# Output projection by seven half-size products in place of eight, with the combinations of attention's output on GpSimd and seven adds onto x1 on VectorE

**Profile.** How to read it: one execution, slowest core, us unless ns; L and a number is a source line. 1 busy time by engine, 2 the same in 40 slices (tenths; PEclk the granted TensorE clock), 3 DMA queues, 4 the chain that set the end, 5 groups by cost and what they waited for, 6 DMA issues and landing times.

```text
span 2857.8 us, 57645 instructions; the slowest of 8 cores (2847.2 to 2857.8 us)
## 1 busy us (share of the span) xinstructions
PE 2740.8 (96%) x18322; PEld 1527.4 (53%) x18322; DVE 1539.8 (54%) x3097; ACT 1217.6 (43%) x2117; POOL 554.8 (19%) x307
## 2 busy tenths in 40 slices
PE   4999999999999999968999999999889999999999
PEld 2666666667777777633444444444334444444444
DVE  6666666556666666664655455555533333333333
ACT  2777777776777777633444444444300000000000
POOL 2111111003444444441000000000121111111111
PEclk9999999999999999989999999999989999999999
DMA  9655555466767677687262444255744544444443
GB/s 206 181 148 147 144 146 144 97 145 186 212 218 210 212 226 222 179 186 160 89 147 85 116 118 119 89 130 129 173 178 174 176 173 171 170 171 172 173 171 126
DMA packets 349503, 458.63 MB, mean 160 GB/s; under 512 B 210320, under 2 KB 282272, under 8 KB 336928
## 3 DMA queue, kind: packets, MB, share of 16 engines
q1 hardware_dynamic: 327552, 395.41, 46.9%
q0 software_dynamic: 12448, 25.97, 6.1%
q10 hardware_dynamic: 9216, 33.56, 2.9%
HBM read 249.64 MB, written 180.36 MB: 150 GB/s over the span
## 4 chain that ended last, share of the span: by engine, by line
PE 92%; DMA 3%; DVE 2%; issue 1%; ACT 1%; POOL 1%; SPq 0%; DVEq 0%; ACTq 0%; POOLq 0%
PE pc L1286 22%; PE pc L1222 13%; PE pc L1325 12%; PE pc L1333 11%; PE pc L1240 7%; PE pc L1214 6%; PE pf L1139 4%; PE pf L1095 4%; PE pa L1333 4%; PE pa L1286 4%; PE pa L1159 2%; PE pa L1115 2%; DMA hscr<-arena 2%; DMA arena<-x 1%; ACT arena L517 1%
## 5 line engine op out<-in xcount | busy, mean ns | idle before, releaser
L517 ACT ACTIVATE arena<-pf 128x512 bf16<-128x512 f32 x1024 | 602.7, 597 | 264.3 <-PE pf L1139 147.7
L1286 PE MATMUL pc<-arena 128*128 128x512 bf16 x3072 | 688.4, 380 | 21.5 <-DVE arena L956 18.9
L1286 PEld LDWEIGHTS pc<-arena 128*128 128x128 bf16 x3072 | 300.9, 98 | 388.3 <-issue 30.3
L1222 PE MATMUL pc<-arena 128*128 128x256 bf16 x3584 | 464.2, 273 | 32.8 <-DMA arena<-arena 30.3
L1222 PEld LDWEIGHTS pc<-arena 128*128 128x128 bf16 x3584 | 349.8, 98 | 98.0 <-issue 34.5
L1047 DVE SCALAR_TENSOR_TENSOR arena<-pc,arena 128x512 f32<-128x512 f32 x192 | 132.8, 692 | 432.8 <-PE pc L1325 268.1
L1325 PE MATMUL pc<-arena 128*128 128x512 bf16 x1536 | 344.3, 381 | 15.3 <-DVE arena L1000 14.3
L1333 PE MATMUL pc<-arena 128*128 128x512 bf16 x1536 | 342.4, 379 | 3.0 <-DMA arena<-w,idxw 2.5
L962 DVE SCALAR_TENSOR_TENSOR arena<-pc,arena 128x512 bf16<-128x512 f32 x256 | 176.9, 691 | 282.2 <-ACT arena L602 162.2
L1480 POOL TENSOR_TENSOR arena<-arena,ctxT 128x1024 f32<-128x1024 f32 x64 | 150.2, 2367 | 611.5 <-DMA arena<-x1scr 611.5
L1240 PE MATMUL pc<-arena 128*128 128x512 bf16 x1024 | 265.6, 379 | 0.8 <-DMA arena<-arena 0.4
(11 more groups left out here) (101 smaller groups left out, 2837.1 us busy)
## 6 DMA issues: line engine op xcount, KB each, us to landing
arena<-x SPq DMA_DIRECT2D x64, 1024.0 KB, 6.3
hscr<-arena SPq DMA_DIRECT2D x128, 512.0 KB, 3.1
arena<-hscr SPq DMA_DIRECT2D x64, 1024.0 KB, 5.4
x1scr<-arena SPq DMA_DIRECT2D x32, 1024.0 KB, 4.5
arena<-x1scr SPq DMA_DIRECT2D x32, 1024.0 KB, 9.5
out<-arena ACTq DMA_DIRECT2D x64, 512.0 KB, 4.6
xqscr<-arena SPq DMA_DIRECT2D x16, 1792.0 KB, 7.4
arena<-xqscr SPq DMA_DIRECT2D x16, 1792.0 KB, 10.5
```

The costliest lines, as they stand in the source:

```text
L517: act.activation(qk[f % 4][:, h * 512:h * 512 + 512], PF[:, h * 512:h * 512 + 512], AF.Exp).then_inc(s_exp, 1)
L1222: i_m = pe.matmul(bank[:, jj * 256:(jj + 1) * 256], wt[:, dc, c:c + 128], xt[:, dc, :], start=(first and dc == 0 and jj == 0), stop=(dc == ...
L1286: i_m = pe.matmul(bank, wt[:, dc, :], mv[:, dc, :], start=(first and dc == 0), stop=(dc == 3), skip_group_check=True)
```

**Timings so far.**

- time, median of 3 runs: 2860.71 us (2857.14 to 2861.9)
- profiled execution, its own time: 2859.34 us
- span in the profile, slowest core: 2857.8 us (all cores 2847.2 to 2857.8)
- busy over the span: PE 96%, VectorE 54%, ScalarE 43%, GpSimd 19%
- 680 to 1150 us (five stretches): PE busy 469.6 of 470 us, VectorE 321.1, ScalarE 342.1, GpSimd 221.9
- output projection's matmuls (L1240): 1024, the first at 659.6 us, the last at 1239.7 us
- granted clock, mean of the cores: 0.989 to 0.99

**Task.**

```python
x = x + attn(layernorm(x))        # 16 heads of 64, 256 features, linear attention
x = x + ffn(layernorm(x))         # top-1 expert of 8 for the whole sequence, 1024 -> 4096 -> 1024

# attn:
q_prime = exp(einsum('bnhd,df->bnhf', q, wq_feat)); k_prime = exp(einsum('bnhd,df->bnhf', k, wk_feat))
D_inv = 1.0 / (einsum('bnhf,bhf->bnh', q_prime, k_prime.sum(axis=1)) + 1e-06)
context = einsum('bnhf,bnhd->bhfd', k_prime, v)
out = einsum('bnhf,bhfd,bnh->bnhd', q_prime, context, D_inv)
return out.reshape(b, n, H * DH) @ Wproj + bproj
```

**Modification.** The output projection of 256 tokens is seen as a 2x2 block product (tokens by halves of the inner dimension, times halves of Wproj). Before, it was four 128x512 outputs of eight matmuls each; now it is seven products of four matmuls each, on sums and differences of the blocks, 28 matmuls in place of 32. The combinations of Wproj are made once by VectorE in iteration T = 34, those of attention's transposed output by GpSimd, four operations for each u. Products 1, 6, 7 and 4 accumulate one on the other in one PSUM bank; in another product 2 stands alone, and then 3 accumulates on 5; VectorE adds the bank onto x1 after each of the seven (four adds before). The first token half of x1 is complete only after product 3, so its statistics are taken in i = 0 of the next iteration (i = 3 before), and the normalisation on ScalarE moves from steps 4, 5, 8, 9 to 6, 7, 10, 11. The waits of other queues on the adds and products count seven for each u in place of four.

```diff
@@ -125,6 +125,11 @@
     attk = [bvw(102400 + 4096 * i, 128, 2048) for i in range(2)]
     attT = [bvw(110592 + 4096 * i, 128, 2048).rearrange("p (c t) -> p c t", t=256)
             for i in range(2)]
+
+
+    as2, as3, as4 = [[bvw(133376 + 3072 * i + 1024 * j, 128, 512)
+                      .rearrange("p (c t) -> p c t", t=128) for i in range(2)]
+                     for j in range(3)]
...
-    PLAN_P = [(0, 0, 4), (0, 4, 8), None, None, (1, 0, 4), (1, 4, 8), None, None,
-              (2, 0, 4), (2, 4, 6), None, (2, 6, 8), (3, 0, 4), (3, 4, 8), None, None]
+    PLAN_P = [1, 2, None, None, 6, 5, None, None, 7, None, None, None, 4, 3, None, None]
     T_END = 2 * NG + NH + 4
...
                 if 37 <= T and T - 37 < NH:
                     L = NH + T - 37
-                    if k == 1:
+                    if k == 4:
                         ln_rstd(L)
-                    if k in (4, 5, 8, 9):
-                        if k == 4 and L >= NH + 2:
+                    if k in (6, 7, 10, 11):
+                        if k == 6 and L >= NH + 2:
                             act.wait_ge(s_yst[L % 2], 16 * ((L - NH) // 2))
                             act.wait_ge(s_ysum, 2 * (L - NH - 1))
-                        if k == 4 and L < NH + 2:
+                        if k == 6 and L < NH + 2:
                             act.wait_ge(s_tx[L % 2], 16 * (NH // 2))
-                        apply_y(L, xB[(L - NH) % 4], k - 4 if k < 8 else k - 6)
+                        apply_y(L, xB[(L - NH) % 4], k - 6 if k < 8 else k - 8)
...
-        def residual(u, r):
-            t, half = r // 2, r % 2
-            n = 4 * u + r
+
+
+        ADDS = {1: (0, 0, 0), 2: (0, 0, 1), 6: (0, 1, 0), 5: (1, 1, 0), 7: (1, 1, 4),
+                4: (1, 0, 0), 3: (0, 1, 3)}
+        NTH = {n: i + 1 for i, n in enumerate((1, 2, 6, 5, 7, 4, 3))}
+
+        def residual(u, n):
+            t, half, before = ADDS[n]
             dst = xB[u % 4][:, t * D + half * 512:t * D + half * 512 + 512]
-            dve.wait_ge(s_pj, n + 1)
-            dve.wait_ge(s_bp, 2 * u + t + 1)
-            dve.scalar_tensor_tensor(dst, (CX if half == 0 else CY)[1], 1.0, dst,
+            dve.wait_ge(s_pj, 7 * u + NTH[n])
+            if before:
+                dve.wait_ge(s_res, 7 * u + before)
+            else:
+                dve.wait_ge(s_bp, 2 * u + t + 1)
+            dve.scalar_tensor_tensor(dst, (CX if n in (1, 6, 7, 4) else CY)[1], 1.0, dst,
                                      ALU.mult, ALU.add).then_inc(s_res, 1)
+
+        c_wp = {}
+
+        def wcombine_p(step):
+
+            W = WB
+            if step == 0:
+                dve.wait_ge(s_wp, 16)
+                c_wp[0] = mark(dve.tensor_tensor(W["s3"], W["22"], W["21"], ALU.subtract))
+            elif step == 1:
+                dve.wait_ge(s_d, c_wp[0])
+                c_wp[1] = mark(dve.tensor_tensor(W["21"], W["21"], W["11"], ALU.subtract))
+            elif step == 2:
+                dve.wait_ge(s_d, c_wp[1])
+                c_wp[2] = mark(dve.tensor_tensor(W["s2"], W["22"], W["21"], ALU.subtract))
+            else:
+                dve.wait_ge(s_d, c_wp[2])
+                dve.tensor_tensor(W["s4"], W["12"], W["s2"], ALU.subtract).then_inc(s_wpc, 1)
...
-                if i == 1 and 37 <= T < 37 + NH:
-                    ln_nmr(NH + T - 37)
-                if proj and i in (3, 7):
+                if T == 2 * NG + 2 and i % 2 == 1:
+                    wcombine_p(i // 2)
+                if 37 <= T < 37 + NH:
+                    L = NH + T - 37
+                    if i == 0:
+                        dve.wait_ge(s_res, 7 * (T - 36))
+                        bn(L, xB[(T - 37) % 4], 0)
+                        bn(L, xB[(T - 37) % 4], 1)
+                        aggr(L, 0)
+                    if i == 2:
+                        ln_nmr(L)
+                if proj and i == 7:
                     L = NH + u_p
-                    dve.wait_ge(s_res, 4 * u_p + (2 if i == 3 else 4))
-                    for q in ((0, 1) if i == 3 else (2, 3)):
-                        bn(L, xB[u_p % 4], q)
-                    aggr(L, 0 if i == 3 else 1)
+                    dve.wait_ge(s_res, 7 * u_p + 6)
+                    bn(L, xB[u_p % 4], 2)
+                    bn(L, xB[u_p % 4], 3)
+                    aggr(L, 1)
...
-                if proj and i in (0, 2, 5, 6):
-                    residual(u_p, {0: 0, 2: 1, 5: 2, 6: 3}[i])
+                if proj:
+                    for n in {0: (1, 2), 2: (6, 5), 4: (7,), 6: (4, 3)}.get(i, ()):
+                        residual(u_p, n)
...
-        def outproj(u, r, lo, hi):
-            t, half = r // 2, r % 2
-            n = 4 * u + r
-            if r == 0 and lo == 0:
+        def outproj(u, n):
+            A = {1: attT[u % 2][:, 0:4, 0:128], 2: attT[u % 2][:, 4:8, 0:128], 6: as2[u % 2],
+                 5: attT[u % 2][:, 0:4, 128:256], 7: as3[u % 2],
+                 4: attT[u % 2][:, 4:8, 128:256], 3: as4[u % 2]}[n]
+            B = WB[{1: "11", 2: "12", 6: "s2", 5: "21", 7: "s3", 4: "s4", 3: "22"}[n]]
+            if n == 1:
                 pe.wait_ge(s_ta[u % 2], 16 * (u // 2 + 1))
-            if n < 2 and lo == 0:
-                pe.wait_ge(s_wp, 16)
-                pe.wait_ge(s_c21[1], 2 * NG)
-                pe.wait_ge(s_c12[1], 2 * NG)
-            elif lo == 0:
-                pe.wait_ge(s_res, n - 1)
-            for dc in range(lo, hi):
-                i_p = pe.matmul((CX if half == 0 else CY)[1],
-                                attT[u % 2][:, dc, t * 128:(t + 1) * 128],
-                                WB["raw"][:, dc, half * 512:(half + 1) * 512],
-                                start=(dc == 0), stop=(dc == 7), skip_group_check=True)
-            if hi == 8:
-                i_p.then_inc(s_pj, 1)
+                if u == 0:
+                    pe.wait_ge(s_wp, 16)
+                    pe.wait_ge(s_c21[1], 2 * NG)
+                    pe.wait_ge(s_c12[1], 2 * NG)
+                else:
+                    pe.wait_ge(s_res, 7 * u - 1)
+            elif n == 2:
+                if u > 0:
+                    pe.wait_ge(s_res, 7 * u)
+            elif n == 6:
+                if u == 0:
+                    pe.wait_ge(s_wpc, 1)
+                pe.wait_ge(s_ac, 4 * u + 3)
+                pe.wait_ge(s_res, 7 * u + 1)
+            elif n == 3:
+                pe.wait_ge(s_ac, 4 * u + 4)
+                pe.wait_ge(s_res, 7 * u + 4)
+            else:
+                pe.wait_ge(s_res, 7 * u + {5: 2, 7: 3, 4: 5}[n])
+            for dc in range(4):
+                i_p = pe.matmul((CX if n in (1, 6, 7, 4) else CY)[1], A[:, dc, :], B[:, dc, :],
+                                start=(n in (1, 2, 5) and dc == 0), stop=(dc == 3),
+                                skip_group_check=True)
+            i_p.then_inc(s_pj, 1)
...
+        def att_combine(u):
+            a11, a12 = attT[u % 2][:, 0:4, 0:128], attT[u % 2][:, 4:8, 0:128]
+            a21, a22 = attT[u % 2][:, 0:4, 128:256], attT[u % 2][:, 4:8, 128:256]
+            pool.wait_ge(s_ta[u % 2], 16 * (u // 2 + 1))
+            pool.tensor_tensor(as3[u % 2], a11, a21, ALU.subtract).then_inc(s_ac, 1)
+            pool.wait_ge(s_ac, 4 * u + 1)
+            pool.tensor_tensor(a21, a21, a22, ALU.add).then_inc(s_ac, 1)
+            pool.wait_ge(s_ac, 4 * u + 2)
+            pool.tensor_tensor(as2[u % 2], a21, a11, ALU.subtract).then_inc(s_ac, 1)
+            pool.wait_ge(s_ac, 4 * u + 3)
+            pool.tensor_tensor(as4[u % 2], a12, as2[u % 2], ALU.subtract).then_inc(s_ac, 1)
+
         pool.wait_ge(s_ctxf, 8)
         pool.memset(ysum, 0.0).then_inc(s_ms, 1)
         pool.memset(onesf, 1.0).then_inc(s_ms, 1)
@@ -1444,6 +1511,7 @@
         for T in range(35, T_END + 1):
             if T - 35 < NH:
                 preadd(T - 35)
+                att_combine(T - 35)
```

More of the change, by code:

```diff
@@ L209, in build_program @@
     s_ta = [sem(f"s_att_transposed{i}") for i in range(2)]
+    s_ac = sem("s_att_combined")
+    s_wpc = sem("s_wp_combined")
     s_pj = sem("s_outproj")
@@ L370, in tpa @@
             if u >= 2:
-                sp.wait_ge(s_pj, 4 * (u - 1))
+                sp.wait_ge(s_pj, 7 * (u - 1))
             sp.dma_start_transpose(out=attT[u % 2].rearrange("p c (t k) -> p (c t) k", k=128),
@@ L375, in x1_store @@
         def x1_store(u):
-            sp.wait_ge(s_res, 4 * (u + 1))
+            sp.wait_ge(s_res, 7 * (u + 1))
             sp.dma_start(out=tok(x1_scr, u, 256), in_=subs(xB[u % 4])
@@ L1259, in pe_prog @@
                 if 0 <= T - 36 < NH and PLAN_P[k] is not None:
-                    outproj(T - 36, *PLAN_P[k])
+                    outproj(T - 36, PLAN_P[k])
                 if k % 2 == 1:
@@ L1280, in pe_prog @@
         pe.wait_ge(s_idx, 1)
-        pe.wait_ge(s_res, 4 * NH)
+        pe.wait_ge(s_res, 7 * NH)
         pe.wait_ge(s_qt, NH * 4)
```

**Predicted.** The prediction took the loop through VectorE's quotients and TensorE's attention to bound the iteration. It summed 45 us for 27 iterations, 8 us for exponentials and 5 us for combinations and the stage's end: 58 us slower, 2918 us, range 2893 to 2942.

**Effect.** Run time went up by 2.5%.

The changed kernel took 2934.54 us (median of 5, 2928.89 to 3338.04) against 2858.26 us (2855.94 to 2861.9) before: a ratio of 1.0253, with a 95% interval of 1.0239 to 1.0268, by which it is some 72 us slower. The highest times come from executions in which one die was granted a lower TensorE clock; the ratios leave them out, the medians do not. The span of the profiled execution is 2928.6 us, 70.8 us more than before.

What follows compares the result with a forecast made beforehand.

Steps and rivals of the forecast that it cites:

- The main mechanism: VectorE between the quotients of steps 13 and 1: already packed, it gets about 2.1 us more, and step 3's attention waits.
- the one-off costs: Weight combinations and the longer chain of adds and statistics at the stage's end: about 5 us added.
- the loop through VectorE: Attention and projection stage: quotients and the attention products waiting for them form a path of 18.8 us, long as the iteration.
- The prediction's iteration: Iterations with projection chains: 20.5 us, about 1.65 us more, in 27 of them, plus 0.3 us for delayed exponentials.
- the 27 us of matmuls: Four 128x512 matmuls fewer per iteration, 0.86 us; step 9's two gain 0.43 us, step 11's two give way to quotient latency.
- The second add and the statistics: VectorE between the quotients of steps 13 and 1: add 0.68 us, statistics 2 x 0.69 us, aggregate some 0.1 us.
- ScalarE's normalisation beside the snapshots: ScalarE in steps 6, 7, 10 and 11: normalisation delays the exponentials by 0.3 us an iteration, 8 us in all.
- The rival on the other side: VectorE absorbs the work in its idle 30%, TensorE stays the bound, 2839 us; chance of faster 0.07.

**Why the prediction was right.**

Forecast were 2918 us (2893 to 2942) and slower with a chance of 0.90; measured were 2934.54 us, and by the ratio 72 us more than before where 58 were forecast. The main mechanism, a VectorE stretch with no room for the added work, held in the runs. Two steps did not: the one-off costs outside the steady iterations were far too small, and the path that was to show the loop through VectorE as the bound does not show it.

- **The main cause.** In each iteration VectorE takes four quotients, and TensorE's next attention product waits for each. The change put the statistics of x1's first token half, and a second add, ahead of the quotient of step 1, in the one stretch in which VectorE already had no room. That stretch grew from 5.04 to 6.94 us, and the iteration from 18.83 to 20.80 us. The prediction's iteration was 1.65 + 0.3 = 1.95 us longer; measured are 1.97, which over 27 iterations is 53 us of the 72. Two runs show that the statistics' place is the larger part: with only the statistics taken behind that quotient the iteration fell to 19.32 us and the ratio to the kernel before from 1.0253 to 1.0086, and the old kernel, with its eight products and with only the new places of statistics and normalisation, became 44 us slower (ratio 1.0153, 1.0095 to 1.0211), its iteration 20.58 us.
- **The step that failed in the mechanism: the loop of 18.8 us as the bound.** The prediction added up a path through quotients and attention products, found it as long as the iteration, and took it for the bound in place of a TensorE that showed 469.6 us busy of 470. But 11.7 of its 18.8 us, from the attention of step 3 to that of step 13, are TensorE's own work in order, so the path is as long as the iteration whatever sets the iteration. It also ends in a quotient put at 1096.04 where the trace has it at 1096.23. In the kernel before TensorE waited for nothing between 700 and 1100 us. What made the forecast come out is how close the loop was behind it: VectorE was busy without a pause from the quotient of step 13 to that of step 1, and between the end of the division's multiply and the next attention product lay 0.45 us at step 3 and 0.25 us at step 11, where 0.25 us is the least that any run shows. That is 0.2 us of room and none.
- **Where the 27 us of matmuls went.** Forecast was that of the four matmuls saved in an iteration two would count and two would not. Measured: the stretch with step 9 fell from 4.41 to 3.99 us, 0.42 where 0.43 was forecast. The stretch with step 11 came only to 4.66 us, from 4.70, once the normalisation was spread out: there a wait for the quotient takes the place of the two matmuls. With statistics and normalisation both placed later in the iteration, where the engines have room, TensorE waited 0.3 us for it in each iteration. That iteration was 18.80 us, as before and not 0.86 us less: 0.43 us were gained in the stretch with step 9, and the second add took 0.39 of them back in the stretch from 13 to 1.
- **The second add and the statistics.** The sum had 0.68 + 1.48 us, about 2.1. Statistics with their aggregate cost 1.50 us (6.54 against 5.04, in the old kernel with the new places), the second add 0.40 and not 0.68 more (6.94 against 6.54). The statistics were right, the add was too high by 0.28. The statistics of the second token half start 0.79 us behind the start of the single add before (1093.16 - 1092.37) and 1.19 us behind that of the first of two adds now (1096.85 - 1095.66): they wait for the last but one of the seven adds only, so the second add fills a part of that wait.
- **ScalarE's normalisation beside the snapshots.** Estimated at 0.3 us; the stretch from 9 to 13 grew by 0.51 us, and with the pieces in steps 6, 8, 12 and 14 it was 4.66 us again. So it costs about 0.5 us. This miss and that of the second add cancel, and the close sum for the iteration, 1.95 against 1.97 us, is partly luck.
- **The step that was mis-sized: the one-off costs.** For the weight combinations and the longer chain of adds and statistics at the stage's end the sum had 5 us. By the traces of the slowest cores they are 4.5 and 1.8 us in the two iterations without q projection, 9.6 us from there to the feed-forward stage, and some 2 us in single iterations, about 18 us. What lies ahead of the first store of x1 (2.4 us more) and in the feed-forward stages (2.8 us less) is within the spread of the cores. The prediction counted the added work at the ends, but not that the waits grow there and that the granted clock then falls: in the iteration where the q projection has ended, TensorE waited 3.27 us for the quotient. Over the 3.2 us from then on the granted clock was 0.55, half speed (1.2 of 2.4 GHz) for most of it, and four 128x512 matmuls took 1.91 us where four usually took 1.02; over the same iteration of the kernel before it was 1.00.
- **GpSimd.** The prediction left it out of the sum. Without its combinations the iteration was 20.77 us against 20.80. It was right to leave it out of the steady iteration, and not quite elsewhere: a small VectorE operation was at times held by GpSimd's other sums, as the last section shows.

The Trainium skill, "PSUM — Partial Sum Buffer", section "Engine vs sequencer instructions", states that the queues of ScalarE, VectorE and GpSimd are strictly first in, first out, and that matmuls start and complete in program order. The traces agree: the quotient of step 1 started 2.61 us after its attention was issued, behind statistics that nothing yet waited for, and in the 1.43 us that TensorE then waited ahead of the attention of step 3 it started none of the matmuls behind it.

The rival on the other side, VectorE absorbing the work in its idle 30% and a gain to 2839 us, would have needed that idle time to lie in the right stretch. It lay in the others: in the changed kernel VectorE still waited 1.96 us ahead of the quotient of step 13.

What stays open: why one iteration of the changed kernel takes 22.8 us, the same one on six of the eight cores, no run isolates; the trace shows the attention waiting 1.78 us there in place of 1.43, and the clock at 0.83 of full speed over the 10 us around it.

**What to carry to other kernels.**

Where engines hand work back and forth several times in an iteration, cut the iteration at those hand-overs and give each stretch its own bound; work that is added is priced in its stretch, and idle time elsewhere does not pay for it. Work that no one waits for yet, such as statistics, goes behind the operation that releases another engine, not ahead of it: the same 1.5 us of work cost 1.5 us an iteration in one place and nothing in the steady iterations in another. Where TensorE is busy all the time in the profile, matmuls taken away pay only in the stretches in which no hand-over is close behind it (0.43 of 0.86 us here). How close it is shows in the time from the end of the releasing operation to the matmul that needs it, beside the least such time in the trace, and not in a path whose length is TensorE's own stream.

**What the runs showed of the hardware that was not expected.**

**A small VectorE operation can be held for as long as a GpSimd operation runs.** The product of mean and reciprocal deviation (L652, 128x2, both inputs in SBUF) took 0.16 us in most steady iterations of the changed kernel and up to 1.60 us in others (core 0), and in the kernel before 0.15 and up to 1.58 us (core 2), so it is not the new combinations alone that do this. In the run with the statistics behind the quotient (core 0) it ends with the GpSimd sums beside it, two of them in this row:

```profile
760.56 4.66 POOL L1482 TENSOR_TENSOR arena<-arena 128x1024 f32<-128x1024 f32 x2
...
763.77 1.47 DVE L652 SCALAR_TENSOR_TENSOR nmr<-mv,rstd 128x2 f32<-128x2 f32 x1
```

763.77 + 1.47 = 765.24 and 760.56 + 4.66 = 765.22. At the end of the stage in the changed kernel (core 2) one of 1.81 us from 1304.42 ended at 1306.23, and two sums of 4.39 us from 1301.83 at 1306.22. The run without the combinations, in which GpSimd is idle in more of the iteration, had it at 0.16 us throughout, between 660 and 1230 us on every core. It lengthened single iterations: the one with the two lines above is 20.4 us where the median is 19.32.

The large adds onto x1 beside the same GpSimd work are not held: 682 ns on average, against 681 before, with one input in PSUM. The Trainium skill, "SBUF — State Buffer", section "Who interferes with whom", states that a VectorE instruction with two SBUF inputs contends with a GpSimd instruction that reads SBUF, and that the later one is blocked until the first is finished; the rows agree on both counts. The same shows at 128x2048 bf16 with both inputs in SBUF: in the changed kernel the same line (L939, core 2) takes 2.96 us from 1319.94, with GpSimd sums running from 1319.16 to 1324.88, and 1.23 us from 1335.26 with no GpSimd sum beside it.
